# Moving the third of four heads from one root on ScalarE to two

## The chip, the cores and the metric

The kernel runs on one core of one Trainium2 chip. The metric is the device time in microseconds (us) of one execution. Engines: TensorE (PE, with PEld for its weight loads), VectorE (DVE), ScalarE (ACT), GpSimd (POOL) and SyncE (SP), which issues DMAs; POOL issues DMAs too.

## The reference

Two transformer layers on x of 8 sequences by 512 rows by 128, all in float32. Layer 0 is hyperbolic attention over 512 keys with 16 heads of 8 dimensions, then a gated FFN; layer 1 is attention over the 8 sequences at each of the 512 positions, then a four-matrix FFN. Each part ends in a layer norm. The change touches only the distance in layer 0:

```python
dist2 = q_norm2 + k_norm2_t - 2.0 * qk
denom = jnp.maximum((1.0 - q_norm2) * (1.0 - k_norm2_t), EPS)
cosh_arg = jnp.maximum(1.0 + 2.0 * dist2 / denom, 1.0 + EPS)
return jnp.arccosh(cosh_arg) / (sqrt_c + EPS)
...
scores = -dist / math.sqrt(HEAD_DIM)
attn = jax.nn.softmax(scores, axis=-1)
out = jnp.einsum('bhls,bhsd->bhld', attn, v)
```

With u = dist2 / denom, arccosh(1 + 2u) = ln(1 + 2(u + sqrt(u(u+1)))) = 2 ln(sqrt(u) + sqrt(u+1)). The kernel uses both forms.

## The kernel before

Layer 0 runs over 32 bodies. Body i holds one group of four heads (of 16) of one sequence: 8 sequences by 4 groups. For each head j of the group there is a 512x512 matrix of u, held transposed in a tile of 128 partitions by 2048 elements. The tiles `U`, `V` and `W` have a slot for each j. One body's work on a head, in order:

- VectorE: `head_r` (L1296) writes reciprocals of the denominator to `U` in four pieces, `head_u` (L1313) multiplies them by the scores from TensorE (L418), in two halves.
- Heads 0 and 1, the members of `TWO_ROOTS`: ScalarE takes sqrt(u) into `V` (L745) and sqrt(u+1) in place into `U` (L747). Heads 2 and 3: VectorE writes u(u+1) to `V` (L1322, in `head_v`), and ScalarE takes one root in place (L750).
- GpSimd issues a DMA of 1 MB that adds `U` to `V` (L1028). The four adds of a body follow each other in one queue.
- ScalarE: logarithm of `V` into `W` (L765) and, one body later, the exponential in place (L771). The two forms differ only in immediates and in the scale `NEGS` or `NEGS2`.
- TensorE: `weigh` (L430) multiplies `W` by the values, in two halves of 16 matmuls, heads 0 and 1 first.

The work is a software pipeline that is written out by hand. Body i on an engine holds steps of many stages: projection of the tile of 128 rows i+8 (L396, L398, then VectorE's L1208, L1213, L1214), its projection into the ball (tile i+6, L1249 to L1281), scores of body i+1, roots and logarithms of body i, exponentials and `weigh` of body i-1, and the output projection, layer norm and FFN of the tiles i-5 and i-6 (L445 to L473, L1352 to L1387). Every engine executes its own list in order, and semaphores tie the lists. The first bodies lack the last stages (output and FFN tiles start in bodies 5 and 6), and the bodies from 24 on lack the first ones. After body 31 comes layer 1, which the change doesn't touch.

ScalarE's list in a full body: load of the root table; two roots of head 0; `keep_recip_q` 0 (L759, a copy out of `bc_pv`, which TensorE's L407 fills); two roots of head 1; small roots (L754, and L776, which waits for VectorE's L1358); copy 1; root of head 2; copy 2; root of head 3; load of the exponential's table; four exponentials; tanh (L781) and gate (L787); load of the logarithm's table; four logarithms. Logarithm 0 overwrites `W` of head 0, so it waits for the first half of `weigh`; each logarithm waits for its own add. TensorE's L407 for the fourth head waits for copy 2, and ahead of `weigh` it has `turn_y1` (L459), the FFN's up and gate matmuls (L466, L473) and a score group.

VectorE's list around L1322: the fourth `head_u`, L1208 (which releases TensorE's L398, behind which stand L407 and L445, `ffn_down`), four small steps up to L1342, `head_v` 2 (L1322), L1213 and L1214 (they wait for L398), L1352 (`yb`, waits for L445), the layer norm's statistics, a second L1352 (`ya`, waits for L455), `head_v` 3 (L1322), then the next body with L1256 (`y_hat`). GpSimd waits for `y_hat` (L984) between its first add and its second.

Some bodies (1, 5, 6, 7, 24, 25, 30, 31) are written out, the others lie in loops. In the written-out ones the logarithm's table load stands behind the wait for `weigh`, in the loops ahead of it.

Of the kernel before, what the change touches and what calls it, by code (L numbers as in the profile page):

```python
# [50 lines left out]
EPS = 1e-8  # L51
LN_EPS = 1e-5
TINY = 1e-18
TWO_ROOTS = (0, 1)
GATES_AT = (0, 0, 2)
EXP_AT = (1, 0, 0)

# [5 lines left out]
def emit(nc, x, w_qkvb, b_qkv, w_o, b_o, b_b, curvature, radial, w_gate, w_up, w_down,  # L63
         w_qkv1, b_qkv1, b_q1, w_o1, b_o1, pos_emb, w1, w2, h1, h2, w3, ffn_scales, s3, out):
    with ExitStack() as ctx:
# [180 lines left out]
        def need(eng, name, value, alone=False):  # L246

            if isinstance(value, int) and value <= 0:
                return
            eng.wait_ge(S[name], value)  # L250
            if not isinstance(value, int) and alone:

                eng.sem_inc(S["passed"], 1)
# [480 lines left out]
        def _(act):  # L734
# [3 lines left out]
            def head_root(n, j):  # L738

                if j in TWO_ROOTS:  # L740

# [3 lines left out]
                    nc.scalar.activation(V[:, j, :], U[:, j, :], ACT.Sqrt).then_inc(S["first_root"], 1)  # L745
                    act.wait_ge(S["first_root"], len(TWO_ROOTS) * n + TWO_ROOTS.index(j) + 1)
                    nc.scalar.activation(U[:, j, :], U[:, j, :], ACT.Sqrt, bias=1.0).then_inc(S["roots_done"], 1)  # L747
                else:
                    need(act, "v_done", (GH - len(TWO_ROOTS)) * n + sum(q not in TWO_ROOTS for q in range(j + 1)))
                    nc.scalar.activation(V[:, j, :], V[:, j, :], ACT.Sqrt).then_inc(S["roots_done"], 1)  # L750
# [10 lines left out]
            def head_log(n, j):  # L761

                roots_added(act, n, j)
                need(act, "pv_done", 2 * n - 1 + j // 2)
                nc.scalar.activation(W[:, j, :], V[:, j, :], ACT.Ln, bias=0.0 if j in TWO_ROOTS else 1.0,  # L765
                                     scale=1.0 if j in TWO_ROOTS else 2.0).then_inc(S["ln_done"], 1)

            def head_exp(n, j):

                act.wait_ge(S["ln_done"], 4 * n + j + 1)  # L770
                nc.scalar.activation(W[:, j, :], W[:, j, :], ACT.Exp,  # L771
                                     scale=NEGS2 if j in TWO_ROOTS else NEGS).then_inc(S["e_done"], 1)

# [1029 lines left out]
```

## Time and profile before

| | us |
|---|---|
| median of 3 runs | 1796.26 (1795.54 to 1798.82) |
| the profiled execution | 1796.18 |
| its span, first to last instruction | 1794.4 |
| VectorE busy | 1397.9 (78%) |
| ScalarE busy | 1216.3 (68%) |
| TensorE busy | 1148.1 (64%), granted clock 0.737 of full on average |
| GpSimd busy | 605.8 (34%) |

The busy shares are means over two layers that are unlike each other. Layer 0 lasts to about 1240 us: there ScalarE and VectorE are both near nine tenths busy. In layer 1, the rest, ScalarE has two to three tenths. The span has to be read in stages, and within a stage by who waits for whom. Time outside the span is 1.8 us.

### The profile page before, as it was taken

To read this page: it belongs to the slowest core of one execution; us is meant where nothing else is said; L and a number is where in the kernel's file an instruction comes from. 1 tells how busy PE (TensorE), PEld (TensorE's weight loads), DVE (VectorE), ACT (ScalarE), POOL (GpSimd) and SP (SyncE) were. 2 spreads that over 40 slices of the span, in tenths; PEclk is the share of its full clock that TensorE was granted. 3 is DMA by queue.
4 is the path that set the end of the run, shared out by engine and by line. 5 is a ranking of instruction groups with operands and counts; after the bars stand their busy time and mean duration, and the time that the engine had idled before them with its cause. 6 is when DMAs were issued, how large, how long until landed. Compare 5 with 4: busy or idle time off the path is not lost. (4 is left out here: it accounts for less than half of the span.)

```text
span 1794.4 us, 19314 instructions
## 1 busy us (share of the span) xinstructions
PE 1148.1 (64%) x3756; PEld 484.6 (27%) x3756; DVE 1397.9 (78%) x2731; ACT 1216.3 (68%) x1047; POOL 605.8 (34%) x985
## 2 busy tenths in 40 slices
PE   2234655766666665666676667555606978979888
PEld 0001111222222222222222222222303444354434
DVE  5797888998899988998899878863485976959721
ACT  3459999988899889898998999995202323223221
POOL 4423323343333434343334311110263552615400
PEclk9997665766666566666566657667756998989989
DMA  1067867765677666765677687673000000000000
GB/s 36 16 121 148 159 121 140 148 134 114 130 139 145 119 124 130 148 127 114 133 145 138 123 156 143 133 153 91 0 0 1 0 3 9 1 12 0 0 12 12
DMA packets 101779, 160.54 MB, mean 89 GB/s; under 512 B 73440, under 2 KB 83936, under 8 KB 85344
## 3 DMA queue, kind: packets, MB, share of 16 engines
q0 software_dynamic: 18432, 134.23, 37.6%
q1 hardware_dynamic: 83296, 25.73, 7.3%
q8 instruction: 20, 0.33, 0.1%
q14 instruction: 31, 0.25, 0.0%
HBM read 6.84 MB, written 2.10 MB: 5 GB/s over the span
## 5 line engine op out<-in xcount | busy, mean ns | idle before, releaser
L1313 DVE SCALAR_TENSOR_TENSOR u<-scores,u 128x1024 f32<-128x1024 f32 x256 | 301.5, 1220 | 19.9 <-PE scores L418 10.8
L1296 DVE TENSOR_SCALAR u<-recip_q_bc,recip_k 128x512 f32<-128x512 f32 x512 | 244.5, 539 | 43.5 <-DMA v<-u 35.2
L418 PE MATMUL scores<-op_qk 64*128 64x512 bf16 x512 | 201.7, 514 | 113.1 <-DVE u L1313 110.6
L765 ACT ACTIVATE w<-v 128x2048 f32<-128x2048 f32 x128 | 235.1, 1900 | 40.6 <-PE bc_pv L430 23.3
L771 ACT ACTIVATE w<-w,curvature_sb 128x2048 f32<-128x2048 f32 x128 | 245.8, 1991 | 0.4
L430 PE MATMUL bc_pv<-w,v_group 128*9 128x512 f32 x1024 | 217.6, 683 | 12.5 <-DVE recip_q_bc L1285 7.3
L641 PE MATMUL scores<-u,qk_rows 128*128 128x512 f32 x512 | 221.2, 593 | 0.4 <-DVE u L1616 0.4
L1028 POOL DMA_DIRECT2D v<-u x128 | 124.5, 1098 | 116.9 <-ACT u L747 89.8
L1322 DVE SCALAR_TENSOR_TENSOR v<-u 128x2048 f32<-128x2048 f32 x64 | 146.3, 2287 | 0.0
L407 PE MATMUL bc_pv<-op_qk,sel_inv 64*128 64x512 bf16 x128 | 75.2, 588 | 106.6 <-ACT recip_q_bc L759 85.3
L641 PEld LDWEIGHTS scores<-u,qk_rows 128*128 128x128 f32 x512 | 97.7, 191 | 124.6 <-issue 122.4
L1046 POOL TENSOR_TENSOR silu_gate<-silu_gate,up 128x384 f32<-128x384 f32 x28 | 34.3, 1226 | 284.5 <-DVE silu_gate L1380 284.5
L745 ACT ACTIVATE v<-u 128x2048 f32<-128x2048 f32 x64 | 122.3, 1911 | 8.4 <-DVE u L1313 8.0
L398 PE MATMUL wide<-w_qkvb_sb,x_t 128*128 128x512 f32 x64 | 66.4, 1141 | 93.8 <-DVE x_t L1208 93.8
L747 ACT ACTIVATE u<-u 128x2048 f32<-128x2048 f32 x64 | 122.3, 1910 | 2.0
L750 ACT ACTIVATE v<-v 128x2048 f32<-128x2048 f32 x64 | 122.4, 1915 | 0.6 <-DVE v L1322 0.6
L418 PEld LDWEIGHTS scores<-op_qk 64*128 64x128 bf16 x512 | 41.1, 108 | 234.4 <-DVE u L1313 130.8
L430 PEld LDWEIGHTS bc_pv<-w,v_group 128*9 128x9 f32 x1024 | 42.7, 99 | 179.4 <-issue 144.3
L322 POOL TENSOR_TENSOR recip_q_bc<-w 128x1024 f32<-128x1024 f32 x20 | 76.5, 3863 | 37.5 <-issue 18.9
L316 POOL TENSOR_TENSOR recip_q_bc<-w 128x1024 f32<-128x1024 f32 x20 | 52.5, 2636 | 97.7 <-DVE w L1585 74.6
L466 PE MATMUL wide<-y_t,w_up_sb 128*128 128x128 f32 x168 | 46.0, 447 | 55.5 <-DVE y_t L1371 55.5
L897 ACT ACTIVATE u<-scores,qk_rows 128x512 f32<-128x512 f32 x32 | 22.0, 687 | 77.9 <-PE scores L641 77.9
(264 smaller groups left out, 2195.3 us busy)
## 6 DMA issues: line engine op xcount, KB each, us to landing
v<-u POOLq DMA_DIRECT2D x128, 1024.0 KB, 9.7
x_in<-in_x SPq DMA_DIRECT2D x32, 64.0 KB, 1.7
op_qk<-qk_rows SPq DMA_TRANSPOSE x128, 2.5
qk_rows<-in_h SPq DMA_DIRECT2D x2, 1024.0 KB
out_x<-x_res SPq DMA_DIRECT2D x8, 256.0 KB, 2.2
qk_rows<-in_w SPq DMA_DIRECT2D x3, 256.0 KB
w_qkvb_sb<-in_w_qkvb SPq DMA_DIRECT2D x1, 256.0 KB, 2.6
qk_rows<-in_pos_emb SPq DMA_DIRECT2D x16, 0.3 KB
```

Of the source, the lines that this page charges most:

```text
L418: ins = nc.tensor.matmul(SC[half][:, c, :], OP[64 * e:64 * e + 64, p, 1, kt * P:(kt + 1) * P], OP[64 * e:64 * e + 64, p, 0, :], start=True ...
L430: ins = nc.tensor.matmul(BCPV[32 * j:32 * j + HD + 1, :], VG[:, kt, j, :], W[:, j, kt * SEQ:(kt + 1) * SEQ], start=(kt == 0), stop=(kt == ...
L641: ins = nc.tensor.matmul(FB[m], w[:, k, m * P:(m + 1) * P], src[:, half, k, :], start=(k == 0), stop=(k == 3))
L745: nc.scalar.activation(V[:, j, :], U[:, j, :], ACT.Sqrt).then_inc(S["first_root"], 1)
L747: nc.scalar.activation(U[:, j, :], U[:, j, :], ACT.Sqrt, bias=1.0).then_inc(S["roots_done"], 1)
L750: nc.scalar.activation(V[:, j, :], V[:, j, :], ACT.Sqrt).then_inc(S["roots_done"], 1)
L765: nc.scalar.activation(W[:, j, :], V[:, j, :], ACT.Ln, bias=0.0 if j in TWO_ROOTS else 1.0, scale=1.0 if j in TWO_ROOTS else 2.0).then_inc ...
L771: nc.scalar.activation(W[:, j, :], W[:, j, :], ACT.Exp, scale=NEGS2 if j in TWO_ROOTS else NEGS).then_inc(S["e_done"], 1)
L1028: nc.gpsimd.dma_start(V[:, j, :], U[:, j, :], accum_op=ALU.add).then_inc(S[f"added_{j}"], 16)
L1296: ins = nc.vector.tensor_scalar(U[:, j, kt * SEQ:(kt + 1) * SEQ], RAS[:, j, :], RB[:, (b % 3) * QT + kt, ds(g * 4 + j, 1)], 1.0 / EPS, ALU ...
L1313: nc.vector.scalar_tensor_tensor(u, SC[half][:].rearrange("p a b -> p (a b)"), 0.0, u, ALU.max, ALU.mult).then_inc(S["u_done"], 1)
L1322: nc.vector.scalar_tensor_tensor(V[:, j, :], U[:, j, :], 1.0, U[:, j, :], ALU.add, ALU.mult).then_inc(S["v_done"], 1)
```

## The change

`TWO_ROOTS` gets head 2 as a third member. All else follows from tests on it: ScalarE's `head_root` takes two roots for head 2, VectorE's `head_v` returns at once for it, the logarithm of head 2 drops its scale of 2 and bias of 1, the exponential uses `NEGS2`, and the counts of `first_root` and `v_done` change with the number of members.

```diff
-TWO_ROOTS = (0, 1)
+TWO_ROOTS = (0, 1, 2)
```

ScalarE, in the loop of the bodies 8 to 23, from copy 1 to the root of head 3 (REGISTER_ALU rows compute semaphore values). Before:

```order
L759 COPY recip_q_bc<-bc_pv 128x512
L750 ACTIVATE v<-v 128x2048
L757 REGISTER_ALU
L250 REGISTER_ALU
L759 COPY recip_q_bc<-bc_pv 128x512
L750 ACTIVATE v<-v 128x2048
```

And in the changed kernel:

```order
L759 COPY recip_q_bc<-bc_pv 128x512
L742 REGISTER_ALU
L745 ACTIVATE v<-u 128x2048
L746 REGISTER_ALU
L747 ACTIVATE u<-u 128x2048
L757 REGISTER_ALU
L250 REGISTER_ALU
L759 COPY recip_q_bc<-bc_pv 128x512
L750 ACTIVATE v<-v 128x2048
```

One root pass of 2048 elements has become two, and copy 2, the root of head 3 and all exponentials stand behind both.

VectorE, in the same loop, from the copy of the transposed x to the first layer norm's sum. Before:

```order
L1208 COPY x_t<-wide 128x128
L1334 COPY o<-turn 128x4x36
L1339 RECIPROCAL recip_z<-o 128x16
L1342 TENSOR_TENSOR o_norm<-o,recip_z 128x128
L1322 SCALAR_TENSOR_TENSOR v<-u 128x2048
L1213 TENSOR_TENSOR y_qkv<-wide,b_qkv_sb 128x384
L1214 TENSOR_TENSOR x_res<-wide,x_res 128x128
L1352 TENSOR_TENSOR yb<-small,x_res 128x128
```

And in the changed kernel:

```order
L1208 COPY x_t<-wide 128x128
L1334 COPY o<-turn 128x4x36
L1339 RECIPROCAL recip_z<-o 128x16
L1342 TENSOR_TENSOR o_norm<-o,recip_z 128x128
L1213 TENSOR_TENSOR y_qkv<-wide,b_qkv_sb 128x384
L1214 TENSOR_TENSOR x_res<-wide,x_res 128x128
L1352 TENSOR_TENSOR yb<-small,x_res 128x128
```

Between L1342 and L1213 nothing is left. The later L1322, of head 3, stays. The lists of TensorE, GpSimd and SyncE are the same.

## Rows read from the trace of the kernel before

**Rows 1.** Stages, cut at root table loads: bodies 1-5, 9-23, 25-30.
```profile
core 0: us, PE busy (x) PEld busy (x) DVE busy (x) ACT busy (x) POOL busy (x), PEclk, DMA share, GB/s
129.59:299.38 169.79, 93.24 (x295) 21.50 (x295) 139.53 (x256) 158.47 (x111) 56.42 (x130) 0.67 0.73 142
404.17:951.12 546.95, 356.34 (x1214) 137.02 (x1213) 493.98 (x1035) 490.88 (x375) 204.93 (x420) 0.63 0.67 131
989.27:1187.21 197.94, 128.60 (x473) 50.60 (x472) 164.31 (x295) 191.89 (x138) 38.45 (x61) 0.66 0.74 142
```

**Rows 2.** The page's costliest groups: busy us, mean ns, idle before.
```profile
L1322 DVE SCALAR_TENSOR_TENSOR v<-u 128x2048 f32<-128x2048 f32 x64 | 146.3, 2287 | 0.0
L747 ACT ACTIVATE u<-u 128x2048 f32<-128x2048 f32 x64 | 122.3, 1910 | 2.0
L750 ACT ACTIVATE v<-v 128x2048 f32<-128x2048 f32 x64 | 122.4, 1915 | 0.6 <-DVE v L1322 0.6
```

**Rows 3.** Waits of DVE, bodies 9 to 23: total us, times, longest.
```profile
DVE yb L1352 <- PE small L445: 11.1, 15, 0.8
```

**Rows 4.** Body 12 in order of time: start, us, engine, line, operands.
```profile
517.25 2.07 PE L398 MATMUL wide<-w_qkvb_sb,x_t 128*128 128x512 f32 x2 [2.72 <-DVE x_t L1208]
517.92 2.28 DVE L1322 SCALAR_TENSOR_TENSOR v<-u 128x2048 f32<-128x2048 f32 x1
519.79 1.65 PE L445 MATMUL small<-w_down_sb,silu_gate 128*128 128x128 f32 x6
521.65 0.29 DVE L1352 TENSOR_TENSOR yb<-small,x_res 128x128 f32<-128x128 f32 x1 [0.77 <-PE small L445]
531.17 7.68 ACT L771 ACTIVATE w<-w,curvature_sb 128x2048 f32<-128x2048 f32 x4
537.25 7.62 PE L430 MATMUL bc_pv<-w,v_group 128*9 128x512 f32 x32
```

**Rows 5.** Waits of ACT, bodies 9 to 23: total us, times, longest.
```profile
ACT recip_q_bc L759 <- PE bc_pv L407: 15.6, 15, 1.4
ACT w L765 <- DMA v<-u: 13.8, 9, 1.7
ACT w L765 <- PE bc_pv L430: 12.7, 6, 2.4
ACT stats_a L776 <- DVE stats_a L1358: 10.2, 15, 0.8
```

**Rows 6.** ACT in body 3 of the ramp, in order of time.
```profile
196.22 1.28 ACT L745 ACT_TABLE_LOAD   x1
...
211.60 7.68 ACT L771 ACTIVATE w<-w,curvature_sb 128x2048 f32<-128x2048 f32 x4
...
222.51 7.31 ACT L765 ACTIVATE w<-v 128x2048 f32<-128x2048 f32 x4 [1.80 <-PE bc_pv L430]
229.94 1.28 ACT L745 ACT_TABLE_LOAD   x1
```

**Rows 7.** PE: `weigh` in body 3, L407 in body 6.
```profile
216.68 7.49 PE L430 MATMUL bc_pv<-w,v_group 128*9 128x512 f32 x32 [1.29 <-DVE recip_q_bc L1285]
...
311.88 0.58 PE L407 MATMUL bc_pv<-op_qk,sel_inv 64*128 64x512 bf16 x1 [1.47 <-ACT recip_q_bc L759]
```

**Rows 8.** Waits of DVE in the bodies 7 and 8.
```profile
DVE u L1296 <- DMA v<-u: 2.1, 2, 1.3
```

**Rows 9.** Waits of ACT from body 25 to the end of layer 0's roots.
```profile
ACT w L765 <- PE bc_pv L430: 3.9, 3, 1.9
ACT L765 <- PE bc_pv L430: 3.3, 2, 2.5
```

**Rows 10.** Body 0: POOL's step ahead of the adds, the adds, the last logarithm.
```profile
108.20 0.60 POOL L984 TENSOR_TENSOR y_hat_sq<-y_hat 128x256 f32<-128x256 f32 x1 [14.62 <-DVE y_hat L1256]
109.35 2.78 POOL L1028 DMA_DIRECT2D v<-u  x3
...
127.62 1.91 ACT L765 ACTIVATE w<-v 128x2048 f32<-128x2048 f32 x1 [3.29 <-DMA v<-u]
```

## The prediction

> **What bounds the kernel now.** I read the page first: ScalarE and VectorE lead, and layer 1, which the change leaves alone, starts near 1240 us. So I cut layer 0 into stages at the loads of the root table, one for each body [rows 1]. The reader is to see three stages with different owners. In the ramp (bodies 1 to 5) ScalarE is busy 158.47 of 169.79 us, in the drain (25 to 30) 191.89 of 197.94 us, which is 97%. In the middle (9 to 23) ScalarE has 490.88 and VectorE 493.98 of 546.95 us: one body lasts 36.46 us, and neither is full.
>
> Next, the waits tell what ends the middle's bodies. VectorE waits in every body for the same thing, `yb` for TensorE's L445 [rows 3]. Body 12 shows why [rows 4]: the copy of x_t releases L398 at 517.25, its two matmuls take 2.07 us, L407 and L445 stand behind it in TensorE's list, and L445 ends at 519.79 + 1.65 = 521.44. `yb` starts at 521.65 after an idle 0.77. L1322 of head 2, the instruction that goes, lies from 517.92 to 520.20 inside this stretch. So the loop that sets the middle runs VectorE, L398, L407, L445, VectorE, and does not contain L1322. ScalarE waits 15.6 + 13.8 + 12.7 + 10.2 = 52.3 us over the 15 bodies, 3.49 a body [rows 5].
>
> **What goes and what comes.** VectorE loses 32 passes of 2.287 us, 73 us busy. ScalarE gets 32 passes. Price of one: the in-place pass starts only when the first has ended, so the pair of 1.91 us passes takes 1.91 + 0.03 (idle 2.0 us over 64 pairs) + 1.91, against 1.915 for the single pass it replaces [rows 2]. Extra: 1.94 us, 62 us in all. The logarithm and the exponential of head 2 change immediates only, the same line L765 already serves both forms at one duration, and both roots use the table that is already loaded: 0 for these. The DMA count stays at four a body.
>
> Here the row and a rule differ. The Trainium skill, ScalarE: Activation LUTs, section What ACT_TABLE_LOAD costs, gives an activation with immediate operands 186 ns plus 0.833 ns an element and lets neighbours overlap by 93 ns: 1.80 us for one more pass at 2048 elements. That overlap can't be had by a pass that needs the one before it, and the trace's 1.94 includes this; by the rule the sum below would be about 1.5 us smaller.
>
> **Middle, bodies 7 to 24.** VectorE: without L1322 it reaches L1213 at about 518.0, and L398 ends at 517.25 + 2.07 = 519.32. It idles 1.3 us there, does L1213 and L1214 0.8 us earlier, and then idles again until the same 521.65. The idle time before `yb` and L1213 together grows from 0.77 to 3.05: gain 0. What is late next is nothing new, it is L445 as before. ScalarE: 1.94 fits into its 3.49 us of waits. Behind the added pass stand copy 2, root 3 and the exponentials. The first two exponentials end at 531.17 + 3.84 = 535.01 and `weigh` starts at 537.25, on VectorE's release: 2.24 us of slack against 1.94, so `weigh` does not move. In bodies whose logarithm waits for DMA the slack is some tenths smaller, and a slip there falls into that DMA wait. Copy 2 also holds L407 and, behind it, L459; VectorE wants their result only after its first `head_r` of the body, which no wait in the middle delays, so I take this for hidden too, without a row that gives the margin. The adds 2 and 3 are queued behind add 1, which waits for VectorE's `y_hat`, and three adds in a row take 18.3 us (body 0, below), some 6 us each, so a root that ends 1.9 us later does not delay the transfer. I take 0 a body; bounds are -1.55 (ScalarE's own floor, 36.46 - 3.49 + 1.94 = 34.91) and +1.94.
>
> One small gain: GpSimd issues add 0 behind y_sq, which waits for L1214, now up to 0.8 us earlier. VectorE waited 2.1 us for adds in the bodies 7 and 8 [rows 8], so -1.0 there.
>
> **Ramp, bodies 1 to 5.** Body 3 [rows 6, 7]: from the root table's load (196.22) the first two exponentials end after 211.60 + 3.84 - 196.22 = 19.22 us, `weigh` starts at 216.68, released by VectorE's copy, 1.24 later. With 1.94 more on ScalarE the exponentials become the last to arrive: `weigh` starts after 19.22 + 1.94 + 0.04 = 21.2. From there the body goes on as now: 222.51 - 216.68 = 5.83 to the first logarithm, 229.94 - 222.51 = 7.43 to the next root table. 34.46 us a body; the written-out bodies 1 and 5 pay their table load of 1.28 behind the wait too. 5 x 34.46 + 2.6 = 174.9 against 169.79 [rows 1]: +5.1. Bounds: waits absorb all (0), or 5 x 1.94 = +9.7.
>
> Body 6: L407 already waits for ScalarE's copy 2, 1.47 us [rows 7], and L459 and VectorE's y_t follow it directly. L459 ends one microsecond after L407 began, and VectorE copies y_t about then. I estimate that half a microsecond of the 1.94 is hidden; from here VectorE owns the pace: +1.4 (bounds 0 and 1.94).
>
> **Drain, bodies 25 to 31.** ScalarE waits for `weigh` only: 3.9 + 3.3 us, 2.5 of it in body 31 [rows 9], so 4.7 in the six bodies of the window. Floor: 197.94 - 4.7 + 6 x 1.94 = 204.9, +6.9. In two or three bodies the later exponentials push `weigh` and keep part of the wait: +0.6. Body 31 has nothing that hides it: +1.9. Together +9.4; bounds 8.8 and 7 x 1.94 = 13.6.
>
> **Body 0.** The adds 1 to 3 were issued at 109.35, held by GpSimd's step that waits for `y_hat` (108.20), and the last logarithm waits 3.29 us until 127.62 for the fourth add: three adds in 18.3 us [rows 10]. `y_hat` stands on VectorE behind the prologue's two L1322; one goes, so the queue starts 2.2 us earlier, and the roots of heads 2 and 3 still end before their turn in it: -2.2 (bounds -2.3 and 0).
>
> **Sum.** -2.2 + 5.1 + 1.4 - 1.0 + 0 + 9.4 = +12.7. The profiled execution took 1796.18 us, 0.08 under the median of the runs, so no correction: 1796.2 + 12.7 = 1808.9.
>
> **Rivals.**
>
> A. The middle slips as well (slower). ScalarE's slack ahead of `weigh` is 2.2 against 1.94. If the extra pass disturbs this, by the later L459 or later adds, `weigh` and the score groups behind it on TensorE start later and VectorE's `head_u` waits. For: the margin is 0.3 us. Against: no row shows VectorE waiting for scores in the middle. At 0.3 to 0.8 us for 18 bodies, +5 to +14: 1814 to 1823. The extreme, ScalarE owning every body, would be +62: 1858, against which its 52.3 us of waits speak.
>
> B. The middle gains (faster). If L398, L407 and L445 ran at the upper clock level of 2.4 GHz, they would end in half of 4.2 us, `yb` would be ready at 519.4, and the freed VectorE would arrive there at about 519.5 without a wait. Then up to 1.55 us a body until ScalarE's floor: 18 x 1.55 = 28, minus the 12.7: 1781. It decides from the point where these three steps take under 3.4 us: then ScalarE's cost in ramp and drain is paid back at 0.7 us a body. The mean granted clock of the middle is 0.63, between the two levels of 1.2 and 2.4 GHz [rows 1]. Against: L398 took 2.07 us [rows 4], and `yb` waited in all 15 bodies [rows 3]. The Trainium skill, TensorE: Matmul & The Clock Gate, section Why this matters for your kernels, asks to avoid idle gaps in TensorE to keep the upper level; the change closes no gap ahead of L398, where TensorE had idled 2.72 us, so by that rule this rival does not happen.
>
> C. It cancels (same). The ramp's waits absorb the pass, the middle gives back 0.4 us a body through earlier adds or a shorter TensorE stretch: 1796.2 - 2.2 + 1.4 + 8.8 - 7 = 1797.
>
> **How the numbers follow.** Forecast 0.68, with its own range from 1796.2 - 2.3 + 0 + 0 - 1.0 + 8.8 = 1801.7 to 1796.2 + 9.7 + 1.9 + 13.6 = 1821.4, most of it within 1803 to 1815. A 0.15 (with 0.01 for the extreme), B 0.09, C 0.08. A measurement of this kernel can tell 0.2%, 3.6 us, from no change. Slower: 0.68 + 0.15 = 0.83; same 0.08; faster 0.09. The range 1800 to 1821 leaves out B, C and the top of A.
>
> **What would show it.** Right: in the trace after, ScalarE's L747 x96 at 1.91 us; the middle's body still 36.5 us, with VectorE idle about 3 us a body for L398 and L445 and ScalarE's waits down from 3.5 to about 1.5 us; ramp bodies near 34.5 us with `weigh` released by L771; drain bodies near 34.2 us; body 0 two microseconds shorter. Wrong: middle bodies of 35 us (B) or over 36.8 us (A), or drain bodies still at 33.

## The result, and the profile of the changed kernel

The changed kernel takes 1807.04 us (median of 5 runs, 1805.22 to 1808.72) against 1796.26 us of the kernel before (5 runs, 1793.74 to 1799.97). The ratio is 1.0060 with a 95% interval of 1.0045 to 1.0076: slower by 0.6%, some 11 us. The forecast was 1808.9. The profiled executions differ by 10.8 us in span, 1805.2 against 1794.4.

Cut at the root table loads as in [rows 1], the two traces differ like this (us; each length is the difference of the start times of two table loads of ScalarE, and L551 is the transpose that first touches the last tile's layer 0 result):

| stretch | before | after | difference | forecast |
|---|---|---|---|---|
| to the start of body 1 | 129.59 | 127.36 | -2.23 | -2.2 |
| bodies 1 to 5 | 169.79 | 173.63 | +3.84 | +5.1 |
| body 6 | 32.36 | 34.29 | +1.93 | +1.4 |
| bodies 7 and 8 | 72.43 | 70.86 | -1.57 | -1.0 |
| bodies 9 to 23 | 546.95 | 546.53 | -0.42 | 0 |
| body 24 | 38.15 | 37.53 | -0.62 | 0 |
| bodies 25 to 30 | 197.94 | 204.90 | +6.96 | +7.5 |
| body 31 to L551 | 53.95 | 54.54 | +0.59 | +1.9 |
| L551 to the end | 553.24 | 555.56 | +2.32 | 0 |
| sum | 1794.4 | 1805.2 | +10.8 | +12.7 |

The work moved as the code says. These are groups of the changed kernel's page (busy us, mean ns, idle before), to be read against [rows 2]:

```profile
L1322 DVE SCALAR_TENSOR_TENSOR v<-u 128x2048 f32<-128x2048 f32 x32 | 73.3, 2291 | 0.0
L747 ACT ACTIVATE u<-u 128x2048 f32<-128x2048 f32 x96 | 183.4, 1910 | 3.1
```

Half of VectorE's V passes are gone, and the second root is there 96 times instead of 64, at an unchanged duration. The windows of the same three stages as in [rows 1] (busy us of PE, PEld, DVE, ACT, POOL, then granted clock, DMA share, GB/s):

```profile
127.36:300.99 173.63, 91.54 (x295) 21.30 (x295) 129.66 (x250) 168.34 (x115) 57.35 (x130) 0.71 0.72 139
406.14:952.67 546.53, 365.84 (x1215) 139.83 (x1215) 461.60 (x1021) 516.75 (x391) 203.61 (x421) 0.64 0.67 131
990.20:1195.10 204.90, 125.67 (x473) 49.01 (x472) 151.79 (x289) 203.34 (x144) 38.73 (x61) 0.70 0.70 137
```

In the middle VectorE's busy time fell by 32.4 us and ScalarE's rose by 25.9, and the length of the stage did not answer to either. In the drain ScalarE is busy 203.34 of 204.90 us: ScalarE's own work fills that stage.

Where VectorE's freed time went in the middle is told by its waits in bodies 9 to 23 (total us, times, longest), to be read against [rows 3]:

```profile
DVE y_qkv L1213 <- PE wide L398: 23.0, 15, 1.5
DVE yb L1352 <- PE small L445: 20.2, 15, 1.4
```

Before, VectorE waited 11.1 us for `yb`; after, it waits 23.0 + 20.2 = 43.2 us in two places, which is 2.1 us more in each body, about the 2.29 us of the pass that went. Body 12 shows it in order of time; [rows 4] are the same instructions before:

```profile
519.18 2.07 PE L398 MATMUL wide<-w_qkvb_sb,x_t 128*128 128x512 f32 x2 [3.52 <-DVE x_t L1208]
521.47 0.56 DVE L1213 TENSOR_TENSOR y_qkv<-wide,b_qkv_sb 128x384 f32 x1 [1.54 <-PE wide L398]
521.72 1.65 PE L445 MATMUL small<-w_down_sb,silu_gate 128*128 128x128 f32 x6
523.58 0.29 DVE L1352 TENSOR_TENSOR yb<-small,x_res 128x128 f32<-128x128 f32 x1 [1.35 <-PE small L445]
```

From L398 to `yb` it is 523.58 - 519.18 = 4.40 us, and before it was 521.65 - 517.25 = 4.40. The pass that lay between them is gone and the distance is the same to the hundredth.

ScalarE's waits in the same window, against [rows 5]:

```profile
ACT recip_q_bc L759 <- PE bc_pv L407: 12.8, 15, 1.1
ACT stats_a L776 <- DVE stats_a L1358: 10.5, 15, 0.8
ACT w L765 <- PE bc_pv L430: 2.4, 5, 0.5
```

Together 25.7 us, 1.71 a body, where it had 3.49. The wait for the DMA is gone from the list and the one for `weigh` has nearly vanished: the new pass was laid into these two (13.8 and 12.7 us before), and the wait for L407 gave 2.8 us more.

### The profile page after: what moved, and what is told of

Its sections match the earlier page's. It is cut to its first block and busy times, and to the rows that moved or that the text cites. A ratio compares the mean times of both kernels' runs of the same rounds, so it can differ in the third digit from the quotient of the medians.

```text
span 1805.2 us, 19337 instructions
## 1 busy us (share of the span) xinstructions
PE 1157.1 (64%) x3756; PEld 488.5 (27%) x3756; DVE 1330.8 (74%) x2699; ACT 1273.9 (71%) x1079; POOL 604.3 (33%) x985
## 5 line engine op out<-in xcount | busy, mean ns | idle before, releaser
L1313 DVE SCALAR_TENSOR_TENSOR u<-scores,u 128x1024 f32<-128x1024 f32 x256 | 301.4, 1219 | 21.3 <-PE scores L418 12.3
L430 PE MATMUL bc_pv<-w,v_group 128*9 128x512 f32 x1024 | 235.8, 670 | 29.9 <-ACT w L771 28.9
L418 PE MATMUL scores<-op_qk 64*128 64x512 bf16 x512 | 195.8, 505 | 80.0 <-DVE u L1313 79.0
L771 ACT ACTIVATE w<-w,curvature_sb 128x2048 f32<-128x2048 f32 x128 | 245.8, 1991 | 0.4
L765 ACT ACTIVATE w<-v 128x2048 f32<-128x2048 f32 x128 | 234.1, 1899 | 6.1 <-DMA v<-u 3.3
L745 ACT ACTIVATE v<-u 128x2048 f32<-128x2048 f32 x96 | 183.5, 1911 | 8.4 <-DVE u L1313 8.1
L407 PE MATMUL bc_pv<-op_qk,sel_inv 64*128 64x512 bf16 x128 | 74.6, 583 | 177.2 <-ACT recip_q_bc L759 156.4
L747 ACT ACTIVATE u<-u 128x2048 f32<-128x2048 f32 x96 | 183.4, 1910 | 3.1
L398 PE MATMUL wide<-w_qkvb_sb,x_t 128*128 128x512 f32 x64 | 66.4, 1141 | 101.2 <-DVE x_t L1208 101.2
L430 PEld LDWEIGHTS bc_pv<-w,v_group 128*9 128x9 f32 x1024 | 47.5, 98 | 211.4 <-issue 147.1
L407 PEld LDWEIGHTS bc_pv<-op_qk,sel_inv 64*128 64x128 bf16 x128 | 12.9, 101 | 269.9 <-ACT recip_q_bc L759 144.6
L1322 DVE SCALAR_TENSOR_TENSOR v<-u 128x2048 f32<-128x2048 f32 x32 | 73.3, 2291 | 0.0
L759 ACT COPY recip_q_bc<-bc_pv 128x512 f32<-128x512 f32 x93 | 53.4, 574 | 21.2 <-PE bc_pv L407 21.2
```

The lines of the kernel that those rows point to most:

```text
L407: nc.tensor.matmul(BCPV[:], SEL[64 * e:64 * e + 64, :], OP[64 * e:64 * e + 64, p, 0, :], start=True, stop=True).then_inc(S["recip_q_ps"], 1)
L418: ins = nc.tensor.matmul(SC[half][:, c, :], OP[64 * e:64 * e + 64, p, 1, kt * P:(kt + 1) * P], OP[64 * e:64 * e + 64, p, 0, :], start=True ...
L430: ins = nc.tensor.matmul(BCPV[32 * j:32 * j + HD + 1, :], VG[:, kt, j, :], W[:, j, kt * SEQ:(kt + 1) * SEQ], start=(kt == 0), stop=(kt == ...
L771: nc.scalar.activation(W[:, j, :], W[:, j, :], ACT.Exp, scale=NEGS2 if j in TWO_ROOTS else NEGS).then_inc(S["e_done"], 1)
L1313: nc.vector.scalar_tensor_tensor(u, SC[half][:].rearrange("p a b -> p (a b)"), 0.0, u, ALU.max, ALU.mult).then_inc(S["u_done"], 1)
```

## The experiments

Times of one group of runs share a chip and the runs of the kernel before (medians 1797.57, 1798.32 and 1795.89 us in the three groups).

**Taking VectorE's pass away alone.** Head 2's V pass is left out and the single root is taken of u itself, so that head's distances are not those of the reference; ScalarE's work stays as before.

```diff
+                elif j == 2:
+                    act.wait_ge(S["u_done"], 8 * n + 2 * j + 2)
+                    need(act, "ln_done", 4 * n)
+                    nc.scalar.activation(V[:, j, :], U[:, j, :], ACT.Sqrt).then_inc(S["roots_done"], 1)
...
-                if j in TWO_ROOTS:
+                if j != 3:
                     return
```

> One part alone: VectorE's u(u+1) of head 2 is left out and ScalarE keeps one root for it, of u instead of u(u+1) (so head 2's scores aren't the reference's). My theory: in the middle (bodies 9 to 23) this pass lies in the time in which VectorE waits for TensorE's L398 and L445 anyway. Expected: middle body 36.4 us as before, body 0 shorter by 2.2 us, bodies 7 and 8 by 1.6 together, in all 1790 to 1794 us. Rival: the pass is on the path of the middle and its 2.29 us only cancelled against ScalarE's added pass; then at least 1 us a body for 18 bodies, 1760 to 1776 us.

Measured: 1793.49 us (10 runs), ratio 0.9979 (0.9967 to 0.9991). Bodies 9 to 23 took 546.31 us. So 73 us less busy time on VectorE are worth 4 us, and the middle gets 0.6 us of it. The total fell into the expected range, but not by the stretches that were named: body 1 started 1.9 us earlier, bodies 7 and 8 took 72.67 us and gave nothing where 1.6 us had been expected, and body 24 gave 2.7 us that had not been expected. Why body 24, and not 7 and 8, is not known.

```profile
403.88:950.19 546.31, 356.22 (x1214) 137.15 (x1215) 462.56 (x1021) 490.86 (x375) 205.63 (x420) 0.64 0.67 131
```

**Adding ScalarE's pass alone.** Three heads take two roots, and VectorE still makes head 2's V pass, into a spare tile that nothing reads. ScalarE still waits for that pass (in a part of the edit that is left out here).

```diff
-TWO_ROOTS = (0, 1)
+TWO_ROOTS = (0, 1, 2)
...
-                if j in TWO_ROOTS:
+                if j < 2:
                     return
...
-                nc.vector.scalar_tensor_tensor(V[:, j, :],
+                nc.vector.scalar_tensor_tensor(L1T[:] if j == 2 else V[:, j, :],
```

> The other part alone: ScalarE takes two roots for head 2, and VectorE still does u(u+1) for it, into a tile that nothing reads, with the same wait of ScalarE for it as in the kernel before. My theory: the added pass costs in ramp, body 6, drain and body 31 only, 3.8 + 1.9 + 7.0 + 0.6 us, the middle stays near 36.4 us a body, body 0 does not get shorter: 1808 to 1812 us. Rival (the middle is paid for by the removed pass): 1 to 1.9 us more for 18 bodies on top: 1828 to 1843 us.

Measured: 1810.45 us (4 runs), ratio 1.0073 (1.0051 to 1.0096). Its bodies 9 to 23 took 546.19 us, and the drain is the changed kernel's:

```profile
410.80:956.99 546.19, 364.41 (x1215) 139.19 (x1215) 493.19 (x1036) 516.75 (x390) 203.87 (x420) 0.64 0.67 131
993.02:1197.92 204.90, 125.46 (x474) 48.85 (x473) 166.05 (x297) 203.33 (x144) 39.69 (x66) 0.71 0.71 137
```

The first line has both engines at their fuller load, 493 and 517 us, and the middle is not longer. Against the trace before, this one is 13.7 us longer: 4.0 in the ramp, 1.9 in body 6, 7.6 from body 25 to L551 and 2.4 behind it, with body 1 0.8 later and 3.0 given back in bodies 7 to 24. So ScalarE's added pass makes the loss in ramp, body 6 and drain; the last stretch is taken up below. VectorE's removed pass pays back the 2 us of body 0: this experiment's body 1 starts at 130.38, not at 127.36.

**The change in the middle only.** Three heads of two roots in bodies 7 to 24, two elsewhere.

```diff
+def roots_of(n):
+    return (0, 1) if n < 7 else (0, 1, 2) if n < 25 else (0, 1)
```

> Three heads with two roots in bodies 7 to 24 only, two heads in all others. My theory: ramp and drain cost nothing then, the middle gives back the 2 to 3 us of bodies 7, 8 and 24: 1791 to 1796 us. Rival one: the slowdown sits in the middle: 1803 to 1810 us. Rival two: part of it is layer 1, whose stretch was 2.3 us longer in the changed kernel's trace, because of the changed layer 0 ahead of it: layer 1 would then be at its old length here.

Measured: 1796.25 us (10 runs), ratio 0.9991 (0.9981 to 1.0001), just above the span that was expected and not told apart from no change. Bodies 9 to 23: 546.85 us. In the middle the change is worth nothing, neither way. The profiled execution, 1801.09 us, is the longest of the ten. Its bodies 25 to 30, with the roots of the kernel before, took 201.39 us, where six other traces with two roots there took 197.6 to 198.4; so a stretch in a single trace can be 3.5 us off. The second rival is not settled by it: the last stretch was long, 555.19 us, but body 31 to L551 was short, 52.20 us, and the two together took 607.4 us, as in the kernel before.

**What sets the middle.** The kernel before with `ffn_down` (L445) issued ahead of `project_tile` (L398) on TensorE, the roots untouched.

```diff
+                if has(-6):
+                    ffn_down(i - 6)
                 if has(8):
                     project_tile(i + 8, i - 5 if has(-6) else 0)
                 if has(2):
                     spread_pair(i + 2, 0, i, heads=(0,))
-                if has(-6):
-                    ffn_down(i - 6)
```

> The kernel before, with one move in TensorE's list: the FFN's down matmuls (L445) ahead of the transposition and projection of tile i+8 instead of behind them. My theory: VectorE's wait of 0.74 us for L445 in each of 17 bodies goes, and nothing else has the same length: 1783 to 1790 us. Rival: ScalarE with its waits for adds and for the weighing matmuls sets the middle: same as before within 2 us, 1794 to 1798.

Measured: 1783.38 us (4 runs), ratio 0.9919 (0.9897 to 0.9941). Bodies 9 to 23 took 538.34 us. Its body 12 in order of time:

```profile
510.83 1.49 PE L445 MATMUL small<-w_down_sb,silu_gate 128*128 128x128 f32 x6
...
513.96 2.07 PE L398 MATMUL wide<-w_qkvb_sb,x_t 128*128 128x512 f32 x2 [1.43 <-DVE x_t L1208]
...
514.64 2.28 DVE L1322 SCALAR_TENSOR_TENSOR v<-u 128x2048 f32<-128x2048 f32 x1
...
516.84 0.55 DVE L1213 TENSOR_TENSOR y_qkv<-wide,b_qkv_sb 128x384 f32 x1
...
517.50 0.28 DVE L1352 TENSOR_TENSOR yb<-small,x_res 128x128 f32<-128x128 f32 x1
```

L445 is long done, and `y_qkv` and `yb` carry no idle time in brackets any more. From L398 to `yb` it is now 3.54 us instead of 4.40, and VectorE is busy all of that time. What stands in the loop now is L1322 itself, which the next experiment tests.

**The change behind that order.** The changed kernel with `ffn_down` first as well.

> The changed kernel with ffn_down issued ahead of project_tile in TensorE's list, as in e4_early2. In e4 the middle bodies take 35.89 us and VectorE waits only 1.5 us of each while ScalarE waits 3.0: VectorE is next in line. Theory (a gate is gone, so VectorE's time now counts): without the V pass of head 2 the middle bodies go to 34.6 to 35.2 us, where ScalarE's own 34.5 us of work bound them; with the ends' +12 that is 1776 to 1785 in all, level with e4. Rival (VectorE's time does not count in the middle in any order): bodies stay at 35.9 and the whole is e4's plus 10 to 12, 1793 to 1796.

Measured: 1785.85 us (5 runs, 1781.00 to 1788.91), ratio 0.9932 (0.9909 to 0.9955), level with the experiment before as expected, though 0.9 us above the range. The profiled execution is the shortest of the five. Its middle:

```profile
405.89:928.64 522.75, 352.29 (x1219) 135.78 (x1218) 462.13 (x1022) 513.57 (x391) 203.97 (x421) 0.67 0.69 137
```

34.85 us a body against 35.89, and ScalarE is busy 513.57 of 522.75 us. With the wait for L445 gone, the same edit that was worth nothing in the middle is worth 1.04 us a body there.

**Both, in the middle only.** `ffn_down` first and `roots_of` as in the third experiment.

> ffn_down first, and three heads with two roots in bodies 7 to 24 alone; bodies 0 to 6 and 25 to 31 have two, as before. If the two effects are separate (theory), this takes e5's middle and e4's ends: 1766 to 1774, below both kernels and below e4. Rival (what is won per middle body in e5 is paid for by the ends, or is no gain): 1781 to 1786, as e4.

Measured: 1773.83 us (4 runs, 1773.44 to 1774.50), ratio 0.9865 (0.9839 to 0.9890). Middle and drain are those of the two experiments that it is made of: bodies 9 to 23 522.92 us, 25 to 30 198.40. The ramp and body 6 took 171.47 and 33.99 us, 1.6 us more each than in the fourth experiment with the same roots there.

**The change in the drain only.**

```diff
+    return (0, 1) if n < 25 else (0, 1, 2)
```

> The kernel before with three heads of two roots in bodies 25 to 31 alone. Theory: these bodies are on ScalarE's floor, each pays one pass: bodies 25 to 30 take 204.9 instead of 197.9, body 31 0.6 more, and nothing ahead of body 25 moves. If the 2.3 us of the changed kernel's last stretch (last tile's part and layer 1, unchanged code) come with the later end of a slower drain, they come here too: 1805 to 1807. If they are chance or come from further ahead, the last stretch stays at 553.2 and the whole is 1802.5 to 1804.5.

Measured: 1807.58 us (6 runs, 1805.78 to 1812.00), ratio 1.0055 (1.0036 to 1.0073), at the top of the dearer case and slightly over it. Bodies 25 to 30 took 206.23 us, body 31 to L551 54.58, L551 to the end 555.72. Of the 12.3 us of its trace over the one of before, the drain's pass makes 8.3 + 0.6, the end 2.5, and 0.9 come from ahead of body 25. There ScalarE's roots are those of before; VectorE already drops the pass for body 25 in body 24. The 0.9 is a sum of larger parts of both signs: +0.4 in body 0, +2.1 in the ramp, +1.6 in body 6, -1.3 in bodies 7 and 8, +0.1 in bodies 9 to 23, -2.0 in body 24. Bodies 25 to 30 took 1.3 us more than the 204.9 of the floor, all of it in body 25 (35.49 us against 34.16). So seven of the thirty-two bodies hold most of the change's loss.

**One root less at the ends.** As the sixth, but one head with two roots in bodies 0 to 6 and 25 to 31; VectorE makes three V passes there.

```diff
+    return (0,) if n < 7 else (0, 1, 2) if n < 25 else (0,)
```

> As e6, but with one head of two roots in bodies 0 to 6 and 25 to 31 (its V pass of head 1 back on VectorE there). In the drain of the kernel before, VectorE is busy 27.6 us of 33 and ScalarE nearly all. Theory (ScalarE bounds the ends): a body there gets up to 1.9 us shorter until VectorE's 29.9 busy us and its gaps bound it, some 31 to 31.5 us, 5 to 15 us below e6: 1755 to 1765. Rival (a pass handed to VectorE stands in the way of its own short operations, the ramp's above all): the ends get no shorter or longer, 1768 to 1785.

Measured: 1782.97 us (4 runs), ratio 0.9915 (0.9889 to 0.9940): the rival's case, 9 us above the sixth. Bodies 25 to 30 took 207.64 us. One of its drain bodies shows what holds them up:

```profile
1072.19 4.49 DVE L1333 SCALAR_TENSOR_TENSOR v<-u 128x2048 f32<-128x2048 f32 x2
...
1076.60 0.28 DVE L1363 TENSOR_TENSOR yb<-small,x_res 128x128 f32<-128x128 f32 x1
1077.03 0.45 PE L459 MATMUL small<-ident_f,o_norm 128*128 128x128 f32 x1 [6.64 <-DVE yb L1363]
...
1080.01 0.15 DVE L1369 TENSOR_SCALAR stats_a<-stats_a 128x1 f32<-128x1 f32 x1
1080.19 0.20 ACT L786 ACTIVATE stats_a<-stats_a 128x1 f32<-128x1 f32 x1 [3.12 <-DVE stats_a L1369]
```

(L1333, L1363, L459 and L786 are L1322, L1352, L451 and L776 of the other listings, moved by the added lines.) Two V passes now stand ahead of `yb` on VectorE, so `yb`, the transposes and the statistics of both tiles come late, and ScalarE waits 3.12 us for `stats_a` where it had saved 1.94. VectorE is busy 30.1 us a body, where 29.9 was worked out; what was missed is that its order, not its load, passes the delay on.

**The same two kernels again.**

> The changed kernel once more. Its last stretch (from the last tile's first transpose to the end, unchanged code) took 555.6 us in its profile, 553.2 in the one of before. If the length belongs to the kernel, it is 555 to 556 again; if it is drawn anew in each execution between the two lengths seen in all profiles so far, 553.1 to 553.3 is as likely.

> The kernel before once more, for the same question from the other side: 553.1 to 553.3 if the length belongs to the kernel, 555 to 556 possible if it is drawn in each execution. Its other stretches say how far each repeats: bodies 1 to 5 169.8, 6 32.4, 7 and 8 72.4, 9 to 23 546.9, 24 38.2, 25 to 30 197.9.

Measured (one run each): 1807.91 and 1797.44 us. The changed kernel repeats every stretch of the table within 0.4 us, its last one at 555.61. The kernel before repeats its stretches from body 6 to body 30 within 0.4 us too, but its ramp took 170.85 us this time, not 169.79. From L551 on it took 555.19 us, not 553.24, and body 31 to L551 was shorter, 52.25 instead of 53.95. Taken together, from body 31 on, it took 607.2 us the first time and 607.4 the second, and the changed kernel 610.1 and 610.2.

**A version for both ends.** The sixth, with three heads of two roots in body 0 too, for the 2.2 us that the change won there.

```diff
+    return (0, 1) if 0 < n < 7 else (0, 1, 2) if n < 25 else (0, 1)
```

> e6 with three heads of two roots in body 0 too (bodies 0 and 7 to 24 three, 1 to 6 and 25 to 31 two). Theory: body 0 gets 2.2 us shorter, as in the changed kernel, since its last weighing waits for the V pass of head 2; body 1 then starts 2.2 earlier and with two roots keeps its length: 1770.5 to 1772.5. Rival (body 1 is set by what arrives by DMA, whose times do not move with body 0): the gain is given back in bodies 1 and 2, 1773 to 1775 as e6.

Measured: 1769.99 us (5 runs, 1767.37 to 1774.13), ratio 0.9852 (0.9838 to 0.9865), the fastest of all, 26 us under the kernel before. Body 1 started at 127.87 instead of 129.99, and bodies 1 to 5 took 170.20 us, so nothing was given back. The median lies 0.5 us below the expected range. The profiled execution is the longest of the five.

## Why the prediction came out as it did

**Direction, owner and place: shown.** The middle does not answer to either engine's busy time, and the two single edits show it from both sides (546.31 us with VectorE's pass gone, 546.19 us with ScalarE's pass added, 546.95 us before). That TensorE's order L398, L407, L445 holds it is shown by the fourth experiment, which changes that order alone and gains 0.8%. VectorE's idle time in front of L1213 and `yb` was forecast at 3.05 us a body and is 2.88; ScalarE's waits at 1.5 and are 1.71. One reading beside this was too good: the slack of 2.24 us between the exponentials and `weigh` is body 12's, and in bodies 9 to 23 of the trace before it is 1.75 to 2.3, in some less than the 1.94 of the pass. Nor does body 12 show `weigh` waiting for VectorE: it starts when TensorE's score group ahead of it ends. In the changed kernel `weigh` follows the exponentials by 0.2 to 0.3 us in all fifteen bodies and waits for them in five, 2.5 us in all; the bodies kept their length all the same.

**Price of the pass: right.** The second root starts 1.94 us after the first in the changed kernel's body 3:

```profile
198.64 1.91 ACT L745 ACTIVATE v<-u 128x2048 f32<-128x2048 f32 x1
200.58 1.91 ACT L747 ACTIVATE u<-u 128x2048 f32<-128x2048 f32 x1
...
214.99 7.68 ACT L771 ACTIVATE w<-w,curvature_sb 128x2048 f32<-128x2048 f32 x4
...
222.82 1.28 ACT L765 ACT_TABLE_LOAD   x1
224.11 7.31 ACT L765 ACTIVATE w<-v 128x2048 f32<-128x2048 f32 x4
```

The Trainium skill, ScalarE: Activation LUTs, section What ACT_TABLE_LOAD costs, states an overlap of some 93 ns between neighbouring activations. The trace disagrees for this pair, in which the second pass waits for a semaphore of the first: 200.58 - 198.64 is 1.91 and a gap of 0.03. It agrees for neighbours without such a wait: in body 6 of the kernel before, the second root starts at 302.61 and lasts 1.91, and the copy behind it starts at 304.43, 0.09 before its end.

**Drain: right within 0.6 us.** Bodies 25 to 30 took 204.90, exactly the floor that was worked out; the 0.6 us for exponentials that push `weigh` did not come. ScalarE waits for nothing in the six bodies, so moving `weigh` costs nothing more.

**Body 0: right.** The adds and the last logarithm of body 0, against [rows 10]:

```profile
107.13 1.81 POOL L1028 DMA_DIRECT2D v<-u  x2
...
125.38 1.91 ACT L765 ACTIVATE w<-v 128x2048 f32<-128x2048 f32 x1 [3.34 <-DMA v<-u]
```

The queue starts 2.22 us earlier and the logarithm 2.24. The second experiment, which keeps VectorE's pass, does not have this gain; the eleventh has it.

**Ramp: the mechanism right, the size at least 0.9 too large.** It measured 3.8 us in the pair of traces of the table, 2.8 to 4.2 with the repeats of both kernels, where 5.1 was forecast. `weigh` is released by L771, as forecast (the changed kernel's body 3 on TensorE, to be read against [rows 7]):

```profile
219.01 3.24 PE L430 MATMUL bc_pv<-w,v_group 128*9 128x512 f32 x8 [1.86 <-ACT w L771]
```

It starts at 219.01 - 197.34 = 21.67, 0.5 later than the 21.2 of the forecast. The step that failed is "from there the body goes on as now", 5.83 us from `weigh` to the first logarithm. Those 5.83 held 1.80 us in which ScalarE waited for `weigh` [rows 6]. In the rows above the logarithm follows its table load without a wait, 224.11 - 219.01 = 5.10 us after `weigh`: the exponentials had taken up what was left of that wait. Bodies 2 to 4 take 33.87, 34.20 and 34.15 us instead of 34.46.

**Body 6: 1.4 forecast, 1.93 measured, and for another reason.** The forecast followed copy 2 to L459 and L466, and there it is right: L466 starts 14.42 us into the body before and 15.81 after, 1.39 later. But that was not what ended the body. Before, `weigh` in body 6 was released by the exponentials:

```profile
318.81 1.46 PE L430 MATMUL bc_pv<-w,v_group 128*9 128x512 f32 x6 [1.11 <-ACT w L771]
```

ScalarE waited for nothing in this body, before as after, so it pays the pass in full: 32.36 us in both traces of the kernel before, 34.29 in both of the changed one. The margin is thin, however. In the seventh experiment, whose body 6 has two roots as before, `weigh` ended late and the body took 33.98 us without the added pass:

```profile
327.15 1.28 ACT L775 ACT_TABLE_LOAD   x1 [1.64 <-PE bc_pv L438]
```

(L775 and L438 are L765 and L430 there.) What body 6 loses that way the next two gain: bodies 6 to 8 together took 104.79 and 104.80 us before, 105.15 and 105.24 after, 105.11 in the seventh experiment.

**Bodies 7 and 8: -1.0 forecast, -1.57 measured, cause not shown.** VectorE's wait for adds, which was to give the gain, fell from 2.1 us to 1.7 only. The first experiment has the same 1.7 us and took 72.67 us there, no gain at all. The sum of bodies 6 to 8 fits the forecast, +0.4 against +1.4 - 1.0 = +0.4, and this fit is luck in part.

**Body 31: 1.9 forecast, 0.6 measured, and the 0.6 does not repeat.** "Nothing that hides it" was wrong for this pair of traces. The wait for `weigh`, 2.5 us long in body 31 [rows 9], is the cover:

```profile
ACT L765 <- PE bc_pv L430: 1.3, 1, 1.3
```

This is the changed kernel's only such wait from body 25 on. The body's last table load waits for the last `weigh`, which did not move by as much as ScalarE did. But 1.5 of these 2.5 us of cover do not repeat. The same table load in the first trace of the kernel before and in its repeat:

```profile
1211.71 1.28 ACT L765 ACT_TABLE_LOAD   x1 [2.47 <-PE bc_pv L430]
```

```profile
1211.16 1.28 ACT L765 ACT_TABLE_LOAD   x1 [0.96 <-PE bc_pv L430]
```

The `weigh` ahead of it took 8.38 us in the first and 7.39 in the repeat, as in the changed kernel. Repeat against repeat, body 31 to L551 is 54.56 - 52.25 = 2.3 us longer in the changed kernel. So how much is body 31's and how much the last stretch's is not settled. Only the two together repeat: 2.7 to 3.0 us, where 1.9 was forecast.

**The last stretch: 0 forecast, +2.3 measured, not settled.** The code is the same. The rows point to TensorE's granted clock: 180 to 240 us after L551, before, after, and before once more:

```profile
1421.16:1481.16 60.00, 48.98 (x183) 27.83 (x181) 48.63 (x84) 14.66 (x22) 31.33 (x17) 0.97 0.02 5
```

```profile
1429.64:1489.64 60.00, 52.07 (x183) 29.85 (x181) 47.42 (x79) 14.87 (x22) 31.47 (x18) 0.91 0.00 0
```

```profile
1420.41:1480.41 60.00, 51.71 (x182) 29.69 (x180) 47.34 (x80) 14.64 (x21) 31.08 (x17) 0.91 0.00 1
```

TensorE's 183 matmuls cost 3 us more at a mean clock of 0.91. The third row shows that the kernel before can have this as well. From body 31 to the end, the sums of the profiles fall into two groups: 607.0 to 607.4 us (before twice, and experiments one, three, four and six) and 610.1 to 610.8 (after twice, experiments two, five, seven, eight and eleven). All four kernels with three heads of two roots in the drain are in the upper group. But so is the eleventh, whose drain has two. Whether the pace of the drain leads to this course of the clock, or only made it likelier here, these runs don't tell. By what was forecast the total would have been missed by 4 us without it: 12.7 against 10.8 - 2.3 = 8.5.

So, in the pair of traces of the table, four terms of the sum were mis-sized (1.3 too much in the ramp, 0.5 too little in body 6, 0.5 and 1.3 too much in the drain and in body 31), bodies 7 to 24 gave 1.6 us more than forecast, for a reason that stays open, and the last stretch took 2.3 back: 12.7 - 1.3 + 0.5 - 0.5 - 1.3 - 1.6 + 2.3 = 10.8. Misses of 7.5 us in both directions left 1.9 in the total; that it came so close is partly luck. Rival A needed slips that did not come, though its margin was used up: `weigh` starts 0.2 us behind the exponentials, where it was about 2 us before. Rival B did not happen: L398 took 2.07 us as before. Rival C needed the ramp to absorb all of its passes, and it absorbed 5.9 of 9.7 us.

## What to carry to other kernels

Busy shares say which engine could bound a stage; the wait that recurs in every body, and what stands ahead of its releaser in that engine's list, say what does. Two engines were at 90% here and 2 us a body could be taken from the one or given to the other without effect, until two calls on TensorE were swapped; so settle the order first and balance the engines afterwards, stage by stage, since the same edit was worth -1.0 us a body in the reordered middle, +1.2 in the drain and +0.8 in the ramp. When pricing added work, look at every later wait of that engine (it is cover, as in the middle and in the ramp) and at whether the engine already releases the body's last step (then nothing covers, as in body 6).

## What the runs showed of the hardware that was not expected

Identical code took 553.0 to 553.2 us or 555.2 to 556.5 us in its last stretch, with the mean granted clock in one window of 60 us at 0.97 or 0.91. In body 31 of the kernel before, `weigh` took 8.38 us in one execution and 7.39 in another. Such lengths moved 2 to 3 us of a total in which 11 us were to be explained. A stage that differs by such an amount between two traces can't be put down to an edit elsewhere before it has been looked for in a second execution.
